# The last tile of a feed-forward's hidden size: 42 columns in half a tile

**Profiler page.** One profiled execution on the slowest core, in us unless ns is written; L12 is line 12 of the kernel. 1 busy time (PEld: TensorE's weight loads), 2 busy tenths in 40 slices (PEclk: granted clock), 3 DMA queues, 4 the chain that ended last, 5 costly groups with the idle time before them and its releaser, 6 DMA issues.

```text
span 2353.5 us, 31315 instructions; the slowest of 8 cores (2336.8 to 2353.5 us)
## 1 busy us (share of the span) xinstructions
PE 1933.9 (82%) x10067; PEld 880.7 (37%) x10240; DVE 1114.9 (47%) x1621; ACT 850.0 (36%) x1546; POOL 382.5 (16%) x398
## 2 busy tenths in 40 slices
PE   2688888835577888679999999778876799999998
PEld 1233333324433333234444444333332344444444
DVE  6688787649954332642222233434336422222355
ACT  5223133324446677331111002567763111110122
POOL 1010101127730004530000000000045300001000
PEclk9799999965588999789999999889998899999999
DMA  9611111475410001003222242100010122224344
GB/s 215 106 38 53 36 46 45 121 130 126 113 50 9 2 1 28 10 0 63 36 36 41 43 67 49 28 10 1 1 28 9 27 45 36 36 37 80 81 153 161
DMA packets 93309, 129.41 MB, mean 55 GB/s; under 512 B 41856, under 2 KB 59392, under 8 KB 93152
## 3 DMA queue, kind: packets, MB, share of 16 engines
q0 software_dynamic: 28928, 71.05, 17.3%
q1 hardware_dynamic: 64224, 56.35, 8.0%
HBM read 156.48 MB, written 29.36 MB: 79 GB/s over the span
## 4 chain that ended last, share of the span: by engine, by line
PE 67%; DVE 10%; issue 9%; ACT 6%; DMA 3%; POOL 2%; SPq 1%; DVEq 1%; ACTq 0%; another core or an unknown queue 0%; POOLq 0%
PE ps L1862 24%; PE pw L1992 10%; PE pw L1299 5%; PE pw L788 4%; PE ps L2050 3%; PE pw L812 3%; PE pw L1362 3%; PE ps L1343 3%; PE pw L2074 2%; DMA arena<-v_d 2%; DVE arena L547 2%; PE ps L1348 2%; POOL arena L1837 2%; PE pw L1373 1%; DVE arena L1592 1%
## 5 line engine op out<-in xcount | busy, mean ns | idle before, releaser
L1862 PE MATMUL ps<-arena 128*128 128x512 bf16 x2760 | 616.8, 382 | 36.5 <-DVE arena L1880 33.2
L1862 PEld LDWEIGHTS ps<-arena 128*128 128x128 bf16 x2816 | 275.1, 98 | 377.9 <-issue 49.0
L1880 DVE SCALAR_TENSOR_TENSOR arena<-ps,arena 128x512 bf16<-128x512 f32 x176 | 131.5, 750 | 464.8 <-ACT arena L1873 464.8
L1873 ACT ACTIVATE arena<-ps,arena 128x512 bf16<-128x512 f32 x176 | 121.0, 687 | 522.3 <-PE ps L1862 522.2
L1992 PE MATMUL pw<-arena 128*128 128x512 bf16 x1035 | 227.1, 379 | 1.1
L1491 ACT ACTIVATE arena<-ps,arena 128x512 bf16<-128x512 f32 (+1 forms) x448 | 204.6, 525 | 27.9 <-PE ps L1348 25.9
L1633 DVE TENSOR_TENSOR arena<-pw,arena 64x512 bf16<-64x512 f32 x64 | 44.1, 688 | 235.5 <-ACT arena L1506 235.5
L1992 PEld LDWEIGHTS pw<-arena 128*128 128x128 bf16 x1056 | 103.4, 98 | 124.6
L1849 POOL DMA_DIRECT2D arena<-w1p x44 | 23.6, 538 | 707.1 <-PE ps L1862 416.4
L812 PE MATMUL pw<-arena 128*128 128x512 bf16 x500 | 125.9, 401 | 7.6 <-ACT arena L724 4.6
L788 PE MATMUL pw<-arena 128*128 128x512 bf16 x496 | 123.7, 402 | 1.5 <-issue 1.0
(11 more groups left out here) (181 smaller groups left out, 2650.8 us busy)
## 6 DMA issues: line engine op xcount, KB each, us to landing
arena<-w1p POOLq DMA_DIRECT2D x44, 512.0 KB, 5.1
arena<-w2p POOLq DMA_DIRECT2D x32, 352.0 KB, 5.4
arena<-x POOLq DMA_DIRECT2D x16, 512.0 KB, 4.2
out<-arena SPq DMA_DIRECT2D x16, 512.0 KB, 2.6
arena<-x SPq DMA_DIRECT2D x3, 2048.0 KB, 23.3
arena<-wqkv POOLq DMA_DIRECT2D x2, 3072.0 KB, 25.4
kk_d<-arena SPq DMA_DIRECT2D x32, 128.0 KB, 1.8
rq_d<-arena SPq DMA_DIRECT2D x32, 128.0 KB, 1.8
```

The source lines that it names most:

```text
L1862: i = e.e.matmul(m.pb[2 * (n % 2) + a], y.w1[p % 4][:, k * 256 + a * 128:k * 256 + a * 128 + 128], m.xn_at(k, t * 512, 512), start=(k == 0 ...
L1880: e.e.scalar_tensor_tensor(y.h4[p][:, t * 512:(t + 1) * 512], m.pb[2 * (n % 2)], y.b1v[:, 2 * p:2 * p + 1], y.ggb[n % 2], ALU.add, ALU.mul ...
```

**Old kernel.**

| stretch, us from the start | stage | TensorE busy, us | VectorE busy, us | granted clock |
|---|---|---|---|---|
| 1200 to 1300 | first product, layer 0 | 99.51 of 100 | 21.77 | 1.00 |
| 1318 to 1400 | second product, layer 0 | 81.63 of 82 | 24.30 | 1.00 |
| 2060 to 2130 | first product, layer 1 | 69.62 of 70 | 15.02 | 1.00 |
| 2130 to 2206 | second product, layer 1, first half | 75.63 of 76 | 22.11 | 1.00 |
| 2206 to 2242 | last stage, first part | 35.84 of 36 | 18.25 | 1.00 |
| 2242 to 2325 | last stage, second part | 82.53 of 83 | 49.00 | 1.00 |

**Computes.**

```python
HID = int(DIM * 4 * 2 / 3)           # 2730, DIM = 1024
def _layer(x, wqkv, qs, ksc, wo, lg, lb, w1, b1, w2, b2):
    ...
    h = (h - mu) / jnp.sqrt(var + 1e-05) * lg + lb
    h = h @ w1 + b1                      # 1024 -> 2 * 2730
    a, g = jnp.split(h, 2, axis=-1)
    h = a * jax.nn.gelu(g, approximate=False)
    x = x + h @ w2 + b2                  # 2730 -> 1024
    return x
for l in range(DEPTH):                   # DEPTH = 2
    x = _layer(x, ...)
...
g = silu(x)                              # gates the recurrent layer's output
```

**Patch.** Value and gate columns of the last tile (42 each) share one tile of 128 columns, the value in columns 0 to 63 and the gate in 64 to 127, so that its four steps have 8 matmuls instead of 16. ScalarE and VectorE then work on 64 partitions, and VectorE copies the 64 rows of `h4[21]` to partitions 64 to 127. The weights of `w2` stand twice as well. In the second product an output of the second half has 10 full matmuls, and the eleventh for two outputs is one of rows 0 to 63 for the first and one of rows 64 to 127 for the second.

```diff
 def pool_w1(e, m, s, l, p):
-    e.e.dma_start(out=m.lay[l].w1[p % 4], in_=m.d["w1p"][l][p]).then_inc(s(f"g_w1{p % 4}"), 16)
+    n = 1024 if p == TAIL else 2048
+    e.e.dma_start(out=m.lay[l].w1[p % 4][:, 0:n], in_=m.d["w1p"][l][p][:, 0:n]).then_inc(s(f"g_w1{p % 4}"), 16)
+
+def pe_w1_tail(e, m, s, l, t):
+    y = m.lay[l]
+    p, n = TAIL, 88 * l + W1_STEP[TAIL, t]
+    e.wait_ge(s(f"g_w1{p % 4}"), 16 * (W1_LOADS[p % 4] * l + p // 4 + 1))
+    e.wait_ge(s("g_z1"), 8 * (4 * l + t + 1))
+    e.wait_ge(s("g_h4"), n - 1)
+    e.wait_ge(s("g_gg"), n - 1)
+    for k in range(8):
+        i = e.e.matmul(m.pb[2 * (n % 2)], y.w1[p % 4][:, k * 128:k * 128 + 128], m.xn_at(k, t * 512, 512),
+                       start=(k == 0), stop=(k == 7))
+    i.then_inc(s("g_w1m"), 2)
...
 def act_w1(e, m, s, l, p, t):
+    if p == TAIL:
+        e.e.activation(y.ggb[n % 2][0:64, :], m.pb[2 * (n % 2)][64:128, :], AF.Gelu,
+                       bias=y.b1v[64:128, 2 * p:2 * p + 1]).then_inc(s("g_gg"), 1)
+        return
...
 def dve_w1(e, m, s, l, p, t):
+    if p == TAIL:
+        h = y.h4[p][:, t * 512:(t + 1) * 512]
+        e.e.scalar_tensor_tensor(h[0:64, :], m.pb[2 * (n % 2)][0:64, :], y.b1v[0:64, 2 * p:2 * p + 1],
+                                 y.ggb[n % 2][0:64, :], ALU.add, ALU.mult).then_inc(s("g_tail"), 1)
+        e.wait_ge(s("g_tail"), 4 * l + t + 1)
+        e.e.tensor_copy(h[64:128, :], h[0:64, :]).then_inc(s("g_h4"), 1)
+        return
...
 def pe_w2(e, m, s, l, b):
-        for k in range(11):
+        last = 10 if half else 11
+        for k in range(last):
             i = t.matmul(m.pb[4 + n % 4], m.lay[l].w2[r][:, k * 128:(k + 1) * 128],
                          m.lay[l].h4[11 * half + k][:, tt4 * 512:(tt4 + 1) * 512], start=(k == 0), stop=(k == 10))
-        i.then_inc(s("g_w2m"), 1)
+        if not half:
+            i.then_inc(s("g_w2m"), 1)
+        elif tt4 % 2:
+            for x in range(2):
+                rows = slice(64 * x, 64 * x + 64)
+                tx = tt4 - 1 + x
+                t.matmul(m.pb[4 + (n - 1 + x) % 4], m.lay[l].w2[r][rows, 1280:1408], m.lay[l].h4[TAIL][rows, tx * 512:(tx + 1) * 512],
+                         start=False, stop=True).then_inc(s("g_w2m"), 1)
...
-def pe_w2_block(e, m, s, tt4, co):
+def pe_w2_pair(e, m, s, tt4, co0):
     t = e.e
-    n = 96 + 8 * tt4 + co
     e.wait_ge(s("g_w2h"), 16 * 8)
     e.wait_ge(s("g_h4"), 88 * 2)
-    e.wait_ge(s("g_xf"), n - 1)
-    for k in range(11):
-        i = t.matmul(m.ps[2 + co % 2], m.w2h[:, co * 1408 + k * 128:co * 1408 + (k + 1) * 128],
-                     m.lay[1].h4[11 + k][:, tt4 * 512:(tt4 + 1) * 512], start=(k == 0), stop=(k == 10))
-    i.then_inc(s("g_w2m"), 1)
+    for co in (co0, co0 + 1):
+        e.wait_ge(s("g_xf"), 96 + 8 * tt4 + co - 1)
+        for k in range(10):
+            t.matmul(m.ps[2 + co % 2], m.w2h[:, co * 1408 + k * 128:co * 1408 + (k + 1) * 128],
+                     m.lay[1].h4[11 + k][:, tt4 * 512:(tt4 + 1) * 512], start=(k == 0), stop=False)
+    for co in (co0, co0 + 1):
+        rows = slice(64 * (co % 2), 64 * (co % 2) + 64)
+        t.matmul(m.ps[2 + co % 2], m.w2h[rows, co * 1408 + 1280:(co + 1) * 1408],
+                 m.lay[1].h4[TAIL][rows, tt4 * 512:(tt4 + 1) * 512], start=False, stop=True).then_inc(s("g_w2m"), 1)
```

More of the change, by code:

```diff
@@ L1841 @@
 W1_LOADS = (6, 6, 5, 5)
+TAIL = 21
 def pool_w1(e, m, s, l, p):
@@ L1848, in pool_w1 @@
         wait_fronts_done(e, s, l)
-    e.e.dma_start(out=m.lay[l].w1[p % 4], in_=m.d["w1p"][l][p]).then_inc(s(f"g_w1{p % 4}"), 16)
+    n = 1024 if p == TAIL else 2048
[11 more added lines that the diff above has]
+    i.then_inc(s("g_w1m"), 2)
 def pe_w1(e, m, s, l, p, t):
+    if p == TAIL:
+        return pe_w1_tail(e, m, s, l, t)
     y = m.lay[l]
@@ L2058, in pe_p6 @@
         if step is not None:
-            for co in (2 * (step % 4), 2 * (step % 4) + 1):
-                pe_w2_block(e, m, s, step // 4, co)
+            pe_w2_pair(e, m, s, step // 4, 2 * (step % 4))
         if tt is not None:
@@ L2300, in prep_core_inputs @@
                 b1p[l][:n, 2 * i + 1] = bg[lo:hi]
+        n = HID - TAIL * 128
+        b1p[l][64:64 + n, 2 * TAIL] = bg[TAIL * 128:HID]
     m["w1p"] = np.ascontiguousarray(w1p.reshape(2, 8, 128, 22, 256).transpose(0, 3, 2, 1, 4)).reshape(2, 22, 128, 2048)
+    tail = np.zeros((2, 128, 8, 128), dtype=np.float32)
+    for h in range(2):
+        cols = w1f[:, :, h * HID + TAIL * 128:(h + 1) * HID]
+        tail[:, :, :, 64 * h:64 * h + cols.shape[2]] = cols.reshape(2, 8, 128, -1).transpose(0, 2, 1, 3)
+    m["w1p"][:, TAIL] = 0.0
+    m["w1p"][:, TAIL, :, 0:1024] = tail.reshape(2, 128, 1024)
     m["b1p"] = b1p
@@ L2305, in prep_core_inputs @@
     w2p[:, :HID, :] = w2f
+    w2p[:, TAIL * 128 + 64:TAIL * 128 + 64 + HID - TAIL * 128, :] = w2f[:, TAIL * 128:, :]
     m["w2p"] = np.ascontiguousarray(w2p.reshape(2, 2, 11, 128, 8, 128).transpose(0, 1, 4, 3, 2, 5)).reshape(2, 16, 128, 1408)
```

**After the run.** New time over old: 0.9981, so close to no change.

The changed kernel takes 2350.81 us (median of all 24 runs) beside 2354.57 us of the kernel before (24 runs on the same chip). The ratio is 0.9981, with a 95% interval of 0.9973 to 0.9989: 4.5 us faster. The forecast, 2344.8 us with 2350.0 us as its upper bound, promised 8.6 us, about twice that.

What follows compares the result with a forecast made beforehand. The prediction took TensorE to bound the stretches that the change touches, busy over 99% of both feed-forward products. Its terms, -13.8 + 1.7 - 0.5 + 3.2 + 0.8 = -8.6 us, gave 2344.8 us, range 2339.0 to 2350.0.

Steps and rivals of the forecast that it cites:

- three waits in the last stage, 3.2 us: Last stage, first four steps: the next pair waits for the eviction, 0.31 + 0.75 us, three times; 3.2 us lost.
- 13.8 us off: First product, last tile: eight matmuls fewer in each of four steps of two layers, 64 x 0.216 = 13.8 us saved.
- 1.7 us given back: First product's last steps: TensorE waits about 0.2, 0.5 and 0.2 us with two buffers; 1.7 us lost in both layers.
- The pairs of 64 rows, 0.5 us saved by 32 pairs: Second product, 32 places: a pair costs about 0.41 us where two full matmuls cost 0.43; 0.5 us saved in all.
- Two evictions at the end of layer 0, 0.8 us: End of layer 0, second product: the last two evictions queue up; 0.8 us lost.

**Why the prediction was wrong: right in direction, twice too much.**

The main cause of the measured 4.5 us is the shorter first product, which saves 11.4 us; the second product's new form saves almost nothing itself and, with what follows from it, takes about 7.5 us of that back. With the first product's change alone the ratio to the kernel before was 0.9947 and the mean span of the cores 12.1 us shorter (2334.0 against 2346.1 us); with both it was 0.9981 and 4.6 us shorter. Against the first product's change alone, the full change has 4.6 us more in the last stage, 0.5 us at the end of layer 0's second product and 3.0 us in the attention of layer 1 behind it. With the waits in the last stage removed by two more PSUM banks, that stage fell from 131.06 to 126.42 us, its length before the change, and the ratio to 0.9949.

Two steps of the forecast's sum failed. It held all stretches that the change does not touch at their old length, and they grew by 3.5 us as the granted clock fell at other places; and it counted three waits in the last stage, 3.2 us, where there are four and the stage grew by 4.6 us. The forecast was 8.6 us; the stages of the profiled runs give 2.8 us. Of the 5.8 us between the two, 3.5 us are the clock, 1.6 us the second product and 0.7 us the first.

- **The first product, 13.8 us off and 1.7 us given back.** The mechanism held: the last tile's four steps went from 13.84 to 8.05 and 8.21 us, 11.4 us in both layers against 12.1 forecast. The three waits in layer 0 are even, about 0.38 us each, and not 0.2, 0.5 and 0.2 (which make 1.8 us in two layers, where the sum took 1.7). The first is as long as the others because TensorE starts 0.25 us after VectorE ends, a latency that the sum left out. The waits of both layers together come to 2.4 us.
- **The pairs of 64 rows, 0.5 us saved by 32 pairs.** The mechanism was right, and even the small sum (32 times 0.02 us, which is 0.6) too large: two outputs take 4.74 instead of 4.75 us. Two 64-row matmuls side by side last as long as one, but the change from full rows to half rows and back costs 0.2 us for a visit. With four outputs' halves behind one another, a block lasts 9.27 us instead of 9.48 us: a second pair in the same visit costs 0.21 us, and only the visit is dear. The Trainium skill states under "TensorEngine Tiling (Array Packing)", Key Properties, that changing the tiling mode drains TensorE. The trace agrees, as far as it can show it: no weights are loaded for 0.42 us ahead of the half rows and for 0.23 us ahead of the next full ones, and a visit costs 0.2 us.
- **The waits for the evictions in the last stage, 3.2 us.** The mechanism was right, the count was not. The fifth step also follows the fourth without other work between, since the gate's transposes come behind its second product, so there are four waits and not three, each 1.0 to 1.1 us; the stage grew from 126.47 to 131.06 us, 4.6 us.
- **Two evictions at the end of layer 0, 0.8 us.** The half grew from 77.53 to 77.99 us, 0.5 us, with its pairs' small saving in it.
- **The granted clock outside the changed stretches, not in the sum.** In the profiled runs the attention of layer 1 grew by 2.2 us and the end by 1.3 us, on all eight cores. With four banks in the last stage, which leaves everything up to that stage as in the changed kernel, two cores of one run took 305.0 us for this attention and six 308.4 us; the granted clock in its first 30 us was 1.00 on the two and 0.94 on the six. On 60 cores of all the profiled runs the length goes with the place of the clock's first fall: none in the first 30 us, 304.3 to 305.9 us on 27 of 28 cores and 307.0 on the other; one at 9.6 to 10.0 us after the start, as on six cores before the change, 306.1 to 307.8 us; one at 11.4 to 11.6 us, as on all eight cores of the changed kernel, 307.6 to 309.5 us. At the end, the sixteen products behind the same wait of 2.94 us took 3.62 us on one core and 5.30 us on another of one run. And with 1.73 us of useless work put ahead of this attention the mean span was 2341.4 against 2341.5 us. So these microseconds depend on where the clock falls, and not on the time of the instructions that the change put in. That the time of arrival decides where it falls is likely but not shown.

The stages of the profiled runs add up to -5.8 - 5.6 + 0.5 + 2.2 + 4.6 + 1.3 = -2.8 us, inside the interval of the measured ratio (2.6 to 6.4 us faster). The stretches between those of the table moved by 0.3 us at most. The stretch ahead of layer 0's feed-forward, some 955 us, which the change does not touch, differs by more than that from core to core (947 to 964 us in these two runs), and its median was 957.5 us before and 953.8 us in the changed kernel's profile; the rest of the 4.5 us is not assigned.

**What to carry to other kernels.**

Before two matmuls of few rows are put side by side, read from the trace what the change of rows costs next to full matmuls; where it is about as much as a full matmul, as here (0.2 against 0.216 us), one pair in place of two full ones gains nothing, and only several pairs in one visit do. When results that came one after another come together, count the banks and the gaps again in every stage that shares the code, step by step: here one gap more than was counted cost over 1 us. A change with two halves should be timed by halves: here the first product's half alone was 7.5 us better than both. And for differences of a few microseconds, compare stage by stage, since a stretch that was not touched can move by 2 us with the granted clock.

**What was not expected of the hardware.**

- A visit to 64-row matmuls between full ones costs 0.2 us at a granted clock of 1.00 (0.42 us for a lone pair, 0.21 us for a second one behind it).
- The same program's attention took 305.0 or 308.4 us on cores of one run, by where the granted clock fell, though its mean over the attention was 0.91 on a core of either kind; the last products of the kernel took 3.62 or 5.30 us after the same wait. With 1.73 us of added matmuls ahead of this attention the mean span stayed the same, since the attention got shorter by about as much (306.6 to 307.8 against 308.45 us).
